# Attention with a quantised feed-forward: two sets of turned rows, a normalisation in small steps, another prologue

### What is the reference?

```python
xn = layernorm(x)
q, k, v = (split_heads(xn @ W) for W in (Wq, Wk, Wv))
w = softmax(causal(q @ k.T / 64))
mask = clip((key_number + span_val * 1024) / 33, 0, 1)
w = w * mask
w = w / (sum(w) + 1e-8)
attn = merge_heads(w @ v) @ Wo
x_int = clip(round(xn / scale), -127, 127)
ffn = nan_to_num(x_int * scale) @ (ternary_weight - 1).T + bias
out = x + attn + ffn
```

### What does the change do?

It keeps two sets of x1, x2 and xf, chosen by the batch's parity, and turns a batch's rows in pairs 4 and 5 behind the K product, before they were turned at two places in pair 6. The ternary weights are turned there too. The layer normalisation of batches 1 to 3 is cut into thirteen steps, the norm of a batch into two of four blocks. Iteration -1 has plans of its own. In it V comes behind the maxima, the key masks are made in three parts between the low parts, the quantisation scale behind them, and ScalarE takes the logarithm of the key weights behind the copy of K. Eight small memsets go from VectorE to GpSimd, and SyncE waits for the first rows and weights before it asks for the rest. Raw weights lie in the room of the last two batches' normalised rows. The feed-forward products are issued ahead of the output products and ahead of their wait.

```diff
-PE_PLAN = ("T Q+ K+ G11- M0+ M1+ S0 S1 S2 M2+ D1- M3+ V+ S3 S4 M4+ S5 S6 M5+ Y1- X0 M6+ M7+ S7 D0 G3 "
-           "M8+ S8 S9 S10 M9+ Y0 M10+ M11+ X1 W S11 G7")
-ACT_PLAN = "Z Qhi+ Khi+ E0 E1 E2 ln1- ex1- E3 E4 E5 E6 X0 E7 ln0 ex0 E8 E9 E10 X1 E11"
-DVE_PLAN = ("Tc Z Qlo+ Klo+ R0+ R1+ R2+ R3+ t1- Vs+ u1- R4+ o1- R5+ Ya1- X0 R6+ R7+ t0 u0 R8+ o0 q R9+ "
-            "R10+ Ya0 X1 W R11+ Rc+")
+PE_PLAN = ("T Q+ K+ X0 X1 W G11- M0+ M1+ S0 S1 S2 M2+ D1- M3+ V+ S3 S4 M4+ S5 S6 M5+ Y1- M6+ M7+ S7 D0 G3 "
+           "M8+ S8 S9 S10 M9+ Y0 M10+ M11+ S11 G7")
+ACT_PLAN = "Z Qhi+ Khi+ X0 X1 E0 E1 E2 ln1- ex1- E3 E4 E5 E6 E7 ln0 ex0 E8 E9 E10 E11"
+DVE_PLAN = ("Tc Z Qlo+ Klo+ R0+ R1+ X0 X1 W R2+ R3+ t1- Vs+ u1- R4+ o1- R5+ Ya1- q R6+ R7+ t0 u0 R8+ o0 R9+ "
+            "R10+ Ya0 R11+ Rc+")
+PE_FIRST = "Q+ K+ M0+ M1+ M2+ M3+ M4+ M5+ M6+ M7+ M8+ M9+ M10+ M11+ V+"
+DVE_FIRST = ("mask1+ Qlo+ mask2+ Klo+ R0+ R1+ R2+ R3+ R4+ R5+ R6+ R7+ R8+ R9+ R10+ R11+ Rc+ mask3+ Vs+ scale+")
+ACT_FIRST = "Qhi+ Khi+ keys+"
+SP_FIRST = "kext+"
-STEP_OF = {0: 0, 1: 1, 2: 2, 3: 3, 5: 4, 8: 5, 9: 6}
+STEP_OF = {0: "stats1", 1: "var1", 2: "rstd1", 3: "norm1a", 4: "norm1b", 5: "stats2", 6: "stats3", 7: "var2",
+           8: "rstd2", 9: "norm2a", 10: "norm2b", 11: "norm3a", 12: "norm3b"}
     if name in ("X0", "X1"):
-        return i % PAIRS_OF_BATCH == PAIRS_OF_BATCH - 2 and i < N_PAIRS - PAIRS_OF_BATCH
+        return i % PAIRS_OF_BATCH == 4 + int(name[1:]) and i < N_PAIRS - PAIRS_OF_BATCH
...
-        x1 = sb("x1", [P, S], F32R)
-        x2 = sb("x2", [P, S], F32R)
-        xf = sb("xf", [P, S])
+        x1 = [sb(f"x1_{n}", [P, S], F32R) for n in range(2)]
+        x2 = [sb(f"x2_{n}", [P, S], F32R) for n in range(2)]
+        xf = [sb(f"xf{n}", [P, S]) for n in range(2)]
...
+        w_raw = [xn_sb[:, (B - 2 + n) * S:(B - 1 + n) * S] for n in range(2)]
...
+            sp.wait_ge(x_landed[0], 16)
+            sp.wait_ge(w_first_landed, 32)
             sp.dma_start(wv[:, :], wv_dram[:, :]).then_inc(wv_landed, 16)
...
+            pool.wait_ge(consts_done, NCONST)
+            for p in range(2):
+                pool.wait_ge(ext_zero, 2 * p + 2)
+                for h in range(2):
+                    if p or h:
+                        pool.wait_ge(ext_done, 4 * p + 2 * h)
+                    g.memset(kext[p][h * DH:h * DH + 1, :].bitcast(F32), -1.0).then_inc(ext_done, 1)
+                    pool.wait_ge(ext_done, 4 * p + 2 * h + 1)
+                    g.memset(mrow[p][h * DH:h * DH + 3, :].bitcast(F32), 1.0).then_inc(ext_done, 1)
+            pool.wait_ge(ext_done, 8)
...
+            pool.wait_ge(xn_done, KB)
             wgt = fq[0:H, :]
...
-                pe.wait_ge(o_done, halves_upto(i, c))
...
                 if with_ffn:
                     pe.wait_ge(ternT_done, 1)
                     pe.wait_ge(fq_step, (i // NPB + 1) * FQ_STEPS)
+                    for k in range(HB):
+                        t_.matmul(beside[:, k * P:(k + 1) * P], fq[:, c * HALF + k * P:c * HALF + (k + 1) * P],
+                                  ternT[:, :], start=(k == 0), stop=False)
+                pe.wait_ge(o_done, halves_upto(i, c))
                 for k in range(HB):
-                    out = beside[:, k * P:(k + 1) * P]
-                    last = t_.matmul(out, o_sb[c][:, k * P:(k + 1) * P], wo[:, i % NPB, :], start=True,
-                                     stop=not with_ffn)
-                    if with_ffn:
-                        last = t_.matmul(out, fq[:, c * HALF + k * P:c * HALF + (k + 1) * P], ternT[:, :],
-                                         start=False, stop=True)
+                    last = t_.matmul(beside[:, k * P:(k + 1) * P], o_sb[c][:, k * P:(k + 1) * P],
+                                     wo[:, i % NPB, :], start=not with_ffn, stop=(not with_ffn or k == HB - 1))
```

More of the change, by code:

```diff
@@ L62, in happens @@
     if name == "B":
-        return i in (5, 7, 9)
+        return i in (6, 11, 14)
     if name == "store":
@@ L66, in happens, with walk @@
     return True
-def walk(plan):
+def walk(plan, first=""):
     for i in range(-1, N_PAIRS + 1):
-        for word in plan.split():
+        for word in (first if i < 0 else plan).split():
             name = word.rstrip("+-")
@@ L76, in walk @@
                 yield name, pair
-IN_RING = [("X", -2)] + [u for u in walk(PE_PLAN) if u[0][0] in "QKSMV"]
-IN_BESIDE = [u for u in walk(PE_PLAN) if u[0][0] in "TDYXW"]
+IN_RING = [("X", -2)] + [u for u in walk(PE_PLAN, PE_FIRST) if u[0][0] in "QKSMV"]
+IN_BESIDE = [u for u in walk(PE_PLAN, PE_FIRST) if u[0][0] in "TDYXW"]
 PLACE = {u: n for n, u in enumerate(IN_RING)}
@@ L126, in attention_ffn @@
         xn_sb = sb("xn_sb", [P, NB * P])
-        x1 = sb("x1", [P, S], F32R)
-        x2 = sb("x2", [P, S], F32R)
-        xf = sb("xf", [P, S])
+        x1 = [sb(f"x1_{n}", [P, S], F32R) for n in range(2)]
+        x2 = [sb(f"x2_{n}", [P, S], F32R) for n in range(2)]
+        xf = [sb(f"xf{n}", [P, S]) for n in range(2)]
         fq = sb("fq", [P, S])
-        w_raw = [sb(f"w_raw{n}", [P, H * DH]) for n in range(2)]
+        w_raw = [xn_sb[:, (B - 2 + n) * S:(B - 1 + n) * S] for n in range(2)]
         w1 = [sb(f"w1_{n}", [P, H * DH], F32R) for n in range(2)]
@@ L150, in attention_ffn @@
         lnden = sb("lnden", [P, HALF])
-        r0 = [sb(f"r0_{c}", [P, HALF]) for c in range(2)]
+        r0 = sb("r0", [P, HALF])
         rden = sb("rden", [P, HALF])
@@ L201, in attention_ffn @@
         ext_done = sem("ext_done")
+        ext_zero = sem("ext_zero")
         var_done = sem("var_done")
@@ L301, in store @@
                              x_sb[:, b * KB + n0:b * KB + n1, :]).then_inc(out_stored, 16)
-            for name, i in walk(SP_PLAN):
+            for name, i in walk(SP_PLAN, SP_FIRST):
                 if name == "mrow":
@@ L419, in _ @@
                 else:
-                    add_bias((5, 7, 9).index(i) + 1)
+                    add_bias((6, 11, 14).index(i) + 1)
         @block.scalar
@@ L443, in turned @@
                 cols = slice(c * HALF, (c + 1) * HALF)
-                if b > 0 and c == 0:
-                    act.wait_ge(v_ready, b * NPB)
-                    act.wait_ge(fq_step, (b - 1) * FQ_STEPS + 1)
+                if b > 1:
+                    act.wait_ge(v_ready, (b - 1) * NPB)
+                    act.wait_ge(fq_step, (b - 2) * FQ_STEPS + 1)
                 act.wait_ge(turned_ready, 2 * b + c + 1)
-                a.activation(x1[:, cols], src, ACT.Copy).then_inc(x1_done, 1)
-                a.activation(xf[:, cols], src, ACT.Copy).then_inc(xf_done, 1)
+                a.activation(x1[b % 2][:, cols], src, ACT.Copy).then_inc(x1_done, 1)
+                a.activation(xf[b % 2][:, cols], src, ACT.Copy).then_inc(xf_done, 1)
             def high_parts(i, p, name):
@@ L477, in inverses @@
                 act.wait_ge(lnden_done, halves_upto(i, c))
-                a.activation(r0[c][:, :], lnden[:, :], ACT.Exp, scale=-1.0).then_inc(r0_done, 1)
+                a.activation(r0[:, :], lnden[:, :], ACT.Exp, scale=-1.0).then_inc(r0_done, 1)
             rstd_start(1, slice(0, KB))
@@ L482, in _ @@
                 turned(0, c, ring[:, slot("X", -2), c, :])
-            act.wait_ge(wgt_done, 1)
-            a.activation(fq[0:H, :], fq[0:H, :], ACT.Ln).then_inc(lnw_done, 1)
-            for name, i in walk(ACT_PLAN):
+            for name, i in walk(ACT_PLAN, ACT_FIRST):
                 if name in ("Qhi", "Khi"):
@@ L496, in _ @@
                     turned(batch_of_turn(i), int(name[1:]), beside[:, :])
-                elif i == 5:
-                    rstd_start(2, slice(KB, NB))
+                elif name == "keys":
+                    act.wait_ge(wgt_done, 1)
+                    a.activation(fq[0:H, :], fq[0:H, :], ACT.Ln).then_inc(lnw_done, 1)
+                elif STEP_OF[i] == "rstd1":
+                    rstd_start(2, slice(KB, 2 * KB))
+                elif STEP_OF[i] == "rstd2":
+                    rstd_start(3, slice(2 * KB, NB))
         @block.vector
@@ L530, in rstd_finish, with normalise @@
                 then(v.tensor_tensor(rstd[:, bl], rs0[:, bl], tmp[:, bl], ALU.mult))
-            def normalise(b):
-                for n in range(b * KB, (b + 1) * KB):
+            def normalise(b, n0, n1):
+                for n in range(b * KB + n0, b * KB + n1):
                     v.tensor_scalar(xn_sb[:, n * P:(n + 1) * P], x_sb[:, n, :], mv[:, n, 0:1],
@@ L540, in turned @@
                 dve.wait_ge(xf_done, 2 * b + c + 1)
-                v.tensor_tensor(x2[:, cols], src, x1[:, cols].bitcast(F32), ALU.subtract).then_inc(x2_done, 1)
+                v.tensor_tensor(x2[b % 2][:, cols], src, x1[b % 2][:, cols].bitcast(F32), ALU.subtract
+                                ).then_inc(x2_done, 1)
             def quantisation_scale():
@@ L564, in quantise @@
                 if step == 1:
-                    ins = v.tensor_scalar(fq[:, :], xf[:, :], sc[:, 5:6], ACT_QB, ALU.mult, ALU.min)
```

(54 more changed lines are left out.)

### What did one profiled run look like?

The page is one execution under the profiler, slowest core; times in us unless marked ns, Lnnn a source line. Parts: engine busy times, 40 slices in busy tenths (PEclk is TensorE's granted clock), DMA queues, the critical chain, the costliest instruction groups (busy, mean ns, idle before and its releaser), DMA issues.

```text
span 1054.6 us, 19254 instructions
## 1 busy us (share of the span) xinstructions
PE 995.7 (94%) x7169; PEld 638.2 (61%) x7169; DVE 771.0 (73%) x1756; ACT 452.8 (43%) x598; POOL 717.0 (68%) x638
## 2 busy tenths in 40 slices
PE   1799999999999999999899999999999999999996
PEld 0466566665556666666566666666656666666654
DVE  8767687877778877777677777778776677777752
ACT  1145344444434454444354444444534444544441
POOL 5667576767577677676657666686666677677685
PEclk9699899999999999999999999999999999999998
DMA  5000000000000000000000000000000000000000
GB/s 165 2 2 2 2 2 2 2 2 2 2 12 12 2 2 2 2 2 2 1 2 21 2 2 2 2 2 1 3 2 12 12 2 2 2 2 2 2 2 20
DMA packets 12124, 8.44 MB, mean 8 GB/s; under 512 B 1280, under 2 KB 11520, under 8 KB 12032
## 3 DMA queue, kind: packets, MB, share of 16 engines
q1 hardware_dynamic: 11424, 7.08, 2.3%
q10 hardware_dynamic: 608, 0.14, 0.1%
HBM read 4.33 MB, written 2.10 MB: 6 GB/s over the span
## 4 chain that ended last, share of the span: by engine, by line
PE 88%; DVE 7%; POOL 2%; issue 2%; ACT 1%; DMA 0%; POOLq 0%; SPq 0%; DVEq 0%; ACTq 0%
PE ring L830 27%; PE pv L847 22%; PE ring L803 10%; PE ring L790 6%; PE beside L871 6%; PE beside L856 6%; PE ring L780 3%; PE ring L782 3%; PE ring L781 3%; DVE xn_sb L534 1%; POOL psumd L411 1%; PE beside L810 1%; DVE ring L621 1%; PE beside L874 1%; DVE k L598 1%
## 5 line engine op out<-in xcount | busy, mean ns | idle before, releaser
L467 ACT ACTIVATE prob<-ring 128x1024 f32<-128x1024 f32 (+3 forms) x384 | 297.8, 812 | 350.0 <-PE ring L830 341.7
L411 POOL TENSOR_TENSOR psumd<-psumd,prob 128x1024 f32<-128x1024 f32 (+3 forms) x256 | 416.2, 1626 | 29.7 <-ACT prob L467 1.8
L621 DVE CUSTOM_DVE_ANT_0 ring<-ring,causal 128x128 f32<-128x128 f32 (+3 forms) x512 | 240.4, 517 | 101.7 <-PE ring L803 101.6
L830 PE MATMUL ring<-q,k 64*128 64x512 f32 (+3 forms) x2304 | 284.7, 354 | 3.7 <-DVE k L598 2.9
L847 PE MATMUL pv<-prob,v 128*64 128x512 f32 (+3 forms) x1536 | 271.2, 496 | 0.0
L386 POOL TENSOR_SCALAR_AFFINE_SELECT prob<-prob 128x256 f32<-128x256 f32 x256 | 106.8, 419 | 233.4 <-ACT prob L467 231.3
L830 PEld LDWEIGHTS ring<-q,k 64*128 64x128 f32 x2304 | 190.8, 187 | 46.6 <-ACT prob L467 10.5
L847 PEld LDWEIGHTS pv<-prob,v 128*64 128x64 f32 x1536 | 105.6, 138 | 158.7 <-issue 145.4
L625 DVE TENSOR_REDUCE rowmax<-ring 128x2 f32<-128x1024 f32 x128 | 153.4, 1222 | 17.3 <-PE ring L803 14.0
L407 POOL TENSOR_TENSOR psumd<-prob 128x768 f32<-128x768 f32 x64 | 134.2, 2096 | 42.9 <-ACT prob L467 38.1
L803 PE MATMUL ring<-k,q 64*128 64x512 f32 (+3 forms) x768 | 144.0, 412 | 9.1 <-DVE rowmax L625 2.7
(11 more groups left out here) (97 smaller groups left out, 863.0 us busy)
## 6 DMA issues: line engine op xcount, KB each, us to landing
x_sb<-in_L_attn_query SPq DMA_DIRECT2D x4, 512.0 KB, 9.1
out<-x_sb SPq DMA_DIRECT2D x8, 256.0 KB, 2.3
kext<-lnw SPq DMA_DIRECT2D x64, 8.0 KB
mrow<-maxrow SPq DMA_DIRECT2D x64, 4.0 KB
wv<-in_L_attn_Wv SPq DMA_DIRECT2D x1, 512.0 KB, 8.7
wo<-in_L_attn_Wo SPq DMA_DIRECT2D x1, 512.0 KB, 6.5
w_raw<-in_L_attn_Wq SPq DMA_DIRECT2D x1, 448.0 KB, 7.6
w_raw<-in_L_attn_Wk SPq DMA_DIRECT2D x1, 448.0 KB, 10.3
```

Of the source, the lines that this page charges most:

```text
L411: g.tensor_tensor(acc[:, :, lo:HALF], acc[:, :, lo:HALF], pr[:, :, lo:HALF], ALU.add).then_inc(acc_done, 1)
L467: a.activation(prob[n % NPROB][:, :, lo:HALF], ring[:, slot(f"S{t}", i), :, lo:HALF], ACT.Exp, scale=1.0 / DH).then_inc(exp_done, 1)
L621: last = v.tensor_tensor_reduce(out=ring[:, s, h, 0:n], in0=ring[:, s, h, 0:n], in1=causal[:, HALF - n:HALF], scale=1.0, scalar=MASKED, op ...
L830: last = t_.matmul(ring[:, s, h, lo:HALF], k[p][rows, keys], q[p][rows, cols], start=(at == 0), stop=(at == len(parts) - 1))
```

### What were the times without the change?

| what | before |
|---|---|
| median of three runs | 1054.71 us (1050.01 to 1056.48) |
| the profiled execution | 1056.36 us, span 1054.6 us |
| PE busy | 995.7 us, 94% |
| DVE, POOL, ACT busy | 771.0, 717.0, 452.8 us |
| mean granted TensorE clock | 0.980 |
| chain that ended last, share of PE | 88% |
| PE in 40 slices | 1799999999999999999899999999999999999996 |
| PEclk in 40 slices | 9699899999999999999999999999999999999998 |
| GpSimd's splits of the weights in the first 50 us: high parts x4, low parts x4 | 5.9 us, 5.0 us |
| GpSimd's wait for ScalarE's logarithm of the key weights | 5.7 us |
| the last Y: its four output and four feed-forward products, alternating | 0.43 us each from the second on |

### What happened to the run time?

Change in run time: -2.5%.

The changed kernel takes 1027.23 us (median, 1025.47 to 1027.45), the kernel before 1054.88 us over four runs (1050.01 to 1056.48). That is 27.7 us faster by the medians; the ratio is 0.9746, interval 0.972 to 0.9772, or 2.5%. The forecast was 1033 us, between 1023 and 1044.

What follows compares the result with a forecast made beforehand. The prediction took TensorE, busy for 94% of the span, as the bound. Loop 14 us (17 less 3), prologue 6 and tail 2 make 22 us off 1054.7; it predicted 1033 us, range 1023 to 1044.

Steps and rivals of the forecast that it cites:

- The turns: Loop: turns of a batch's rows, moved behind the Q and K products, no longer wait for the output addition; 7 us.
- new small collisions: Loop: 3 us taken off, since two copies of a turn now stand ahead of a pair's first exponentials.
- Small normalisation steps: Loop: halving whole-batch normalisation ahead of the low parts of Q, a stretch said to occur three times, wins about 6 us.
- The ternary weights: Loop: the transposed ternary weights' 1.7 us wait goes, with 3 us lost at low clock around it; counted as 4 us.
- The prologue: Before the second pair's Q product: path some 12 us shorter, but GpSimd ends last near 41 us, so 6 us.
- The tail: End of kernel: four feed-forward products slide into the last 3.6 us wait; 2 us.

### Why was the prediction right, and where its sum was off?

The forecast was 1033 us, 22 us less than before; measured were 1027.23 us, 27.7 less.

**Main cause.** TensorE bounds this kernel, and the gain is idle time of TensorE, with the slowness behind it, most of it taken out of the loop. The largest part is the place of the turns of a batch's rows (the transposed copies that the Q, K and V products read). Before, they stood directly behind an output product in the one PSUM bank that both use, and waited for VectorE to add the output (7.9 us), and the denominator product behind them waited until the turned rows had been read (1.2 us; us in total, times, longest, of the kernel before):

```profile
PE beside L856 <- DVE x L541: 1.2, 3, 0.4
```

With the turns alone put back at those slots, in their new pairs and with everything else of the change kept, the kernel took 1043.78 us instead of 1027.23. Where they stand now, behind the Q and K products, TensorE waits for neither. With the whole loop as before and only the new prologue, the second set of rows and the new tail kept, it took 1046.17 us, so about 19 us of the gain are the loop's. Between the two profiles the turns make 13 us of 29.

**The turns: right mechanism, mis-sized.** The forecast counted 7 us for them, less 3 for new small collisions. The three pairs with turns took 34.9, 36.3 and 34.9 us against 30.0 before, so 16.1 us in all; the changed kernel takes 0.5 us more in each of the six pairs with a turn, 3.0 us. Net 13 us, not 7: the wait rows give only idle time. The 3.0 us are no collisions but the turns' own products, which stood in the loop before too: TensorE is busy through all 30.50 us of such a pair. The small collisions, for which 3 us were taken off, did not come at the turns, where the forecast put them. About 3 us of them came elsewhere, so that size was luck: 0.3 us in each of four pairs with a small normalisation step, and 0.9 us in pairs 16 and 24, where TensorE waits 0.68 us for a row maximum behind a quantisation step that takes VectorE 2.73 us at its new place and took 0.74 at its old one. In pair 6 TensorE was idle for 3.2 us and also busy 1.6 us longer (31.66 against 30.04), of which two turns are about 1 us; the rest I read as matmuls that no longer overlap their neighbours at the gap, which no run isolates. In pair 14 a stretch at half clock took 1.4 us more. The Trainium skill, "Perfetto Trace Analysis", section "Matmuls" under "Optimizing Tensor Performance", says that independent matmul groups should rotate through different PSUM banks so that their reading overlaps the next group. This trace agrees: a turn and an output product back to back in one bank cost 0.9 and 1.7 us of waiting each time.

**The second set of rows won nothing by itself.** With it in place and the turns in pair 6 the kernel took 1044.07 us. It is what allows the better place: with one set, a turn in pair 4 would overwrite rows that the Q, K and V products of pairs 5 to 7 still read. With the turns in new pairs but old slots it took 1043.78 us, so spreading them over two pairs was worth nothing either.

**Small normalisation steps: right mechanism, size in part by luck.** Forecast were 6 us, from one stretch at clock 0.80 that was said to occur three times. It occurred once: pair 5 took 33.91 us at clock 0.95, while pairs 8 and 9 took 32.65 and 31.76 us at clock 1.00. Against the changed kernel these three pairs make 5.9 us (3.9, 0.6 and 1.4, leaving out the turn that now stands in pair 5), of which the small steps in four other pairs take 1.3 back. With whole-batch steps alone the kernel took 1033.28 us, 6.1 more, and 4.1 more between the profiled executions. Up to 5.3 us of VectorE stood ahead of the low parts of Q, and the products that need them waited.

**The ternary weights.** Forecast were 1.7 us of wait and 3 of half clock. Between the two profiles pair 1 shrank by 5.3 us (35.4 to 30.1). With that turn alone back, 2.1 us returned in pair 1, at full clock, and the median rose by 3.1. So the wait was rightly read; that it set off the half clock behind it is not shown, and in the trace of the kernel with the whole loop back the wait stood without the dip. What sets off that dip stays open, and the 3 us forecast for it came true only against an execution that had it.

**The prologue: right, term and reason.** Forecast: the path to the second pair's Q product shortens by some 12 us, GpSimd ends last near 41 us, 6 us are left. Measured: the first maxima were turned 11.0 us earlier (47.0 to 36.0), TensorE then waited 4.4 us, GpSimd's splits ended at 40.7 us, the Q product started at 40.8, and 6.7 us were left. With the splits ahead of the key weights the wait was gone and the kernel took 1023.55 us. Of the 11.0 us, 8.8 are there when the statistics start (5.9 us instead of 14.7, behind VectorE's memsets); what the masks in parts and V behind the maxima gave was not measured alone.

**The tail: wrong step.** Four feed-forward products were to slide into the last 3.6 us wait and win 2 us. From the last turn of maxima to the end it took 0.75 us less. Their bank is free only once the inverse denominators have been read out of it, at 1018.3 us; the products started at 1018.37. So they pass only the 0.7 us in which VectorE scales the values:

```profile
1017.62 0.70 DVE rden L696
1018.33 0.04 issue
1018.37 2.08 PE beside L906 x8
1020.45 1.72 PE beside L910 x8
```

**The sum.** By the profiles: turns 13, prologue 6.7, ternary turn with its clock 5.3, normalisation 4.6 (5.9 less 1.3 for the small steps in pairs 2, 3, 10 and 11), tail 0.75, the remaining pairs -1.5 (pairs 16 and 24 are -1.8 of it); together 29 us, the difference of the spans (1054.6 - 1025.6). The forecast was 22. Its first term, the turns, was 6 us too small; the others were off by 1.5 us or less each and nearly cancel. Some 5.7 us of the 29 are half clock in the profiled execution of before (3.2 in pair 1, 1.1 in pair 5, 1.4 in pair 14), which its fastest executions, at 1048 us, are likely to lack; against those the gain is 21 us.

### What carries over to other kernels?

Where an engine is busy over 90% of the span, look for places where two units in a row use the same PSUM bank, and put one of them behind work in another bank; the row of waits can understate the gain; here 9 us of waits stood for 13 to 17 us of time. Long steps of a helper engine that is 75% busy still cost when they stand ahead of what the bottleneck needs next, so cut them and spread them. And follow a unit moved into a wait back to all its conditions: a bank that is not free keeps it out of the wait.

### What did the runs show of the hardware?

The spread between executions of one program follows TensorE's clock. The kernel before took 1048.2 to 1050.3 us in its executions with a mean granted clock of 0.989 or 0.990, and 1055.6 to 1056.7 us in those of 0.980 to 0.983. So I put some 7 us of it down to stretches at 1.2 instead of 2.4 GHz that are there in one execution and not in another. They came behind gaps: in the two kernels whose turns were put back directly behind an output product, clocks of 0.95 and 0.91 stand in pairs with waits of 0.9 and 1.7 us, and none in their plain pairs. Not every such gap had one: with the turns in pairs 4 and 5, pairs 4, 5, 12 and 20 had the waits at clock 1.00 and pairs 13 and 21 were at 0.95, and pair 6 of the kernel before had both waits at 1.00. The changed kernel has none between pair 0 and the tail, and its four executions differ by 2 us. The Trainium skill, "TensorE: Matmul & The Clock Gate", section "A second HAM failure mode: psum-queue depth-cycling", describes a clock that goes back and forth when TensorE idles for moments between groups. These rows agree in part: between pair 0 and the tail the dips stand only in pairs in which TensorE waited (0.9 and 1.7 us at the turns), but most pairs with such waits had none.

TensorE's prologue ran at the pace of half clock even where the row says 1.00: a 512-column product every 0.43 us from 15.9 us on in the changed kernel, against every 0.23 us at 73 us. The window of that stretch (busy (x) of PE, PEld, DVE, ACT, POOL, then clock, DMA):

```profile
15.90:20.60 4.70, 4.70 (x11) 2.94 (x10) 4.63 (x19) 1.02 (x1) 4.54 (x2) 1.00 0.80 193
```

There I take the pace of the products for the clock, and not the column.

In the changed kernel GpSimd took longer for 16 x 1024 elements with one multiplication (2.77 us) than for an addition and a multiplication with a scalar for each partition of the same size (1.11 us), and for 128 x 896 a subtraction of two tiles (2.05 us, half of 4.10) took less than a multiplication of one (2.43 us, half of 4.85). The profile calls GpSimd's spans rough, but the next instructions start at the same distances (2.85, 1.18, 2.04 and 2.46 us). So three one-line steps on 16 partitions were 7.9 us of the path to the second pair.

VectorE took 0.74 us for the first quantisation step (128 x 1024 elements) of batches 1 to 3 at its old place, where GpSimd had nothing under way at 580.81 us, and 2.71 to 2.74 us at its new one, where at 549.07 us GpSimd was in the midst of two additions of 128 x 1024 elements (548.86 us, 5.15 us together). That GpSimd's work made it slower is likely and not shown by a run of its own.
